# Six held-back products at a sweep's end, and a self-product moved one sweep earlier

### Which function is being tuned?

```python
e  = concat(pu * (du * x[:2048] @ W_u), pi * (di * x[2048:] @ W_i)) + x
h  = A @ (A.T @ e)                                  # sweeps 0 and 1
x1 = layernorm(x + layernorm(h) * gamma + beta + x)
y  = x1
for Wt, b in ((W0, b0), (W1, b1), (W2, b2)):        # sweeps 2, 3, 4
    y = ((A * A) @ y) @ Wt.T + b
x2 = layernorm(x1 + y)
x3 = layernorm(x2 + 1 - 0.1 * x2 - 0.01 * sum(x2 * (A @ x2), axis=1))   # sweep 5
neigh = (A @ x3) / (A.sum(axis=1) + 1)              # sweep 6
x4 = layernorm(x3 + concat(x3, neigh) @ L3_W.T)     # = x3 + x3 @ L3_W[:, :64].T + neigh @ L3_W[:, 64:].T
```

### What was edited?

In the last chunk of sweep 1 (k = 9), NEXT follows THIS by six blocks in place of two; all chunks and sweeps besides keep their lag. The transposes of x3, formerly in sweep 6 behind a chunk's first block, follow the projection one chunk after x3 is finished, in sweep 5 (the last one in the first chunk of sweep 6). They are copied out by ScalarE, formerly by VectorE. The product with the self weights is taken one chunk later again, into the bank `tr[1]`. VectorE adds it with x3 into the place where the result of sweep 6 will stand, before it finishes the chunk at hand, and in sweep 6 one addition from there replaces two.

```diff
+LAST_LAG = {1: 6}
...
-   later.append((at + LAG[s], dict(k=k, i=i, j=j, part=NEXT, ...)))
+   later.append((at + (LAST_LAG.get(s, LAG[s]) if k == NC - 1 else LAG[s]), dict(k=k, i=i, j=j, part=NEXT, ...)))
...
     # ScalarE, behind all squares
+            for c in range(NC):
+                act.wait_ge(x3_transposed, c + 1)
+                if c >= 1:
+                    act.wait_ge(self_projected, c)
+                nc.scalar.copy(x3T, tr[0][0:D, :]).then_inc(x3T_copied, 1)
...
     # TensorE, behind every block
-                if s == SWEEPS - 1 and THIS in first:
-                    if n > (SWEEPS - 1) * NC:
-                        pe.wait_ge(x3T_copied, n - (SWEEPS - 1) * NC)
-                    for q in range(TC):
-                        last = nc.tensor.transpose(tr[0][0:D, q * P:(q + 1) * P], feat[OPERAND[s]][:, st["I"] * TC + q, :], eye_sb[:])
-                    last.then_inc(x3_transposed, 1)
                 for m in project_after.get(k, []):
...
-                    if ms == SWEEPS - 1:
-                        mc = m - (SWEEPS - 1) * NC
-                        pe.wait_ge(x3T_copied, mc + 1)
+                    last.then_inc(projected, 1)
+                    if SELF_FIRST < m <= SELF_FIRST + NC:      # SELF_FIRST = 50
+                        c = m - SELF_FIRST - 1
+                        pe.wait_ge(x_ready, m)
+                        known = max(known, m)
+                        if c >= 1:
+                            pe.wait_ge(x3T_copied, c)
+                        for q in range(TC):
+                            last = nc.tensor.transpose(tr[0][0:D, q * P:(q + 1) * P],
+                                                       feat[OPERAND[SWEEPS - 1]][:, row_chunk(m - 1) * TC + q, :], eye_sb[:])
+                        last.then_inc(x3_transposed, 1)
+                    if SELF_FIRST + 1 < m <= SELF_FIRST + 1 + NC:
+                        c = m - SELF_FIRST - 2
+                        pe.wait_ge(x3T_copied, c + 1)
+                        if c >= 1:
+                            pe.wait_ge(self_added, c)
                         for q in range(TC):
                             for half in (slice(0, D), slice(D, P)):
-                                last = nc.tensor.matmul(nat[m % 2][half, 1, q, :], x3T[:, ...], w_sb[0:D, W_SELF, :], start=True, stop=True)
-                    last.then_inc(projected, 1)
+                                last = nc.tensor.matmul(tr[1][half, q * D:(q + 1) * D], x3T[:, ...], w_sb[0:D, W_SELF, :], start=True, stop=True)
+                        last.then_inc(self_projected, 1)
...
     # VectorE, finish(n) in sweep 6
                     link(V.tensor_tensor(h0[:], src, bcast4(rdeg[:, rows]), ALU.mult))
-                    link(V.tensor_tensor(h0[:], h0[:], nat[n % 2][:, 1], ALU.add))
-                    link(V.tensor_tensor(h0[:], h0[:], feat[RESIDUAL[s]][:, rows, :], ALU.add))
+                    link(V.tensor_tensor(h0[:], h0[:], dst, ALU.add))
...
     # VectorE, behind every block
-                if s == SWEEPS - 1 and ends[n, THIS][0] == k:
-                    ...
-                    V.tensor_copy(x3T, tr[0][0:D, :]).then_inc(x3T_copied, 1)
                 for m in project_after.get(k, []):
+                    if SELF_FIRST + 1 < m <= SELF_FIRST + 1 + NC:
+                        before = slice(row_chunk(m - 2) * TC, (row_chunk(m - 2) + 1) * TC)
+                        dve.wait_ge(self_projected, m - SELF_FIRST - 1)
+                        V.tensor_tensor(feat[OPERAND[SWEEPS]][:, before, :], tr[1][:, 0:TC * D]...,
+                                        feat[RESIDUAL[SWEEPS - 1]][:, before, :], ALU.add).then_inc(self_added, 1)
+                        dve.wait_ge(self_added, m - SELF_FIRST - 1)
                     finish(m)
```

More of the change, by code:

```diff
@@ L19 @@
 SWEEPS = 7
+SELF_FIRST = (SWEEPS - 2) * NC
 UP, DOWN = list(range(NC)), list(range(NC))[::-1]
@@ L153, in plan @@
                     if j in shared:
-                        later.append((at + LAG[s], dict(k=k, i=i, j=j, part=NEXT, source="slot", buf=own, squared=next_w)))
+                        later.append((at + (LAST_LAG.get(s, LAG[s]) if k == NC - 1 else LAG[s]), dict(k=k, i=i, j=j, part=NEXT, source="slot", buf=own, squared=next_w)))
                 while later and at >= later[0][0]:
@@ L313, in layers_kernel @@
         x3T_copied = sem("x3T_copied")
+        self_projected = sem("self_projected")
+        self_added = sem("self_added")
         dve_step = sem("dve_step")
@@ L517, in _ @@
                             last = nc.tensor.transpose(nat_halves[m % 2][:, q, :], rows_q, eye_sb[:])
-                    if ms == SWEEPS - 1:
-                        mc = m - (SWEEPS - 1) * NC
-                        pe.wait_ge(x3T_copied, mc + 1)
+                    last.then_inc(projected, 1)
[14 more added lines that the diff above has]
+                            pe.wait_ge(self_added, c)
                         for q in range(TC):
                             for half in (slice(0, D), slice(D, P)):
-                                last = nc.tensor.matmul(nat[m % 2][half, 1, q, :], x3T[:, q * P + half.start:q * P + half.stop],
+                                last = nc.tensor.matmul(tr[1][half, q * D:(q + 1) * D], x3T[:, q * P + half.start:q * P + half.stop],
                                                         w_sb[0:D, W_SELF, :], start=True, stop=True)
-                    last.then_inc(projected, 1)
+                        last.then_inc(self_projected, 1)
         @block.vector
@@ L658, in _ @@
                     ins.then_inc(partial_saved, 1)
-                if s == SWEEPS - 1 and ends[n, THIS][0] == k:
-                    c = n - (SWEEPS - 1) * NC
-                    dve.wait_ge(x3_transposed, c + 1)
-                    dve.wait_ge(projected, n)
-                    V.tensor_copy(x3T, tr[0][0:D, :]).then_inc(x3T_copied, 1)
-                for m in project_after.get(k, []):
+                for m in project_after.get(k, []):
+                    if SELF_FIRST + 1 < m <= SELF_FIRST + 1 + NC:
+                        before = slice(row_chunk(m - 2) * TC, (row_chunk(m - 2) + 1) * TC)
+                        dve.wait_ge(self_projected, m - SELF_FIRST - 1)
+                        V.tensor_tensor(feat[OPERAND[SWEEPS]][:, before, :], tr[1][:, 0:TC * D].rearrange("p (t d) -> p t d", t=TC),
+                                        feat[RESIDUAL[SWEEPS - 1]][:, before, :], ALU.add).then_inc(self_added, 1)
+                        dve.wait_ge(self_added, m - SELF_FIRST - 1)
                     finish(m)
```

### What does the profiler show before the change?

How to read it: one execution, slowest core, us unless ns; L and a number is a source line. 1 busy time by engine, 2 the same in 40 slices (tenths; PEclk the granted TensorE clock), 3 DMA queues, 4 the chain that set the end, 5 groups by cost and what they waited for, 6 DMA issues and landing times.

```text
span 1362.9 us, 14532 instructions
## 1 busy us (share of the span) xinstructions
PE 1325.4 (97%) x6128; PEld 518.2 (38%) x6128; DVE 500.1 (37%) x736; ACT 440.5 (32%) x341; POOL 50.6 (4%) x55
## 2 busy tenths in 40 slices
PE   7999999999999989999999999999999999999997
PEld 6333334333333323444334443333333344433333
DVE  4999877753233222110011100322112533223434
ACT  2110212111433575655466554455662000000000
POOL 0000000010000000000000000000000000000101
PEclk7999999999999999999999999999999899999999
DMA  9999999999999856878578877588869587869993
GB/s 382 422 421 420 421 421 421 421 421 421 421 421 388 296 182 226 298 263 284 193 283 294 286 253 257 199 282 280 295 223 352 179 277 267 283 220 400 419 421 122
DMA packets 65408, 433.97 MB, mean 318 GB/s; under 512 B 12224, under 2 KB 12608, under 8 KB 12736
## 3 DMA queue, kind: packets, MB, share of 16 engines
q1 hardware_dynamic: 60064, 431.73, 83.1%
q10 hardware_dynamic: 5280, 1.31, 0.4%
HBM read 431.71 MB, written 1.31 MB: 318 GB/s over the span
## 4 chain that ended last, share of the span: by engine, by line
PE 89%; DMA 6%; DVE 3%; issue 1%; POOL 1%; SPq 0%; POOLq 0%; DVEq 0%
PE acc L489 41%; PE acc_next L478 25%; PE acc_next L489 16%; DMA slot<-in_A_transposed 4%; DMA slot<-in_A_natural 2%; PE transposed L463 2%; PE nat L514 1%; PE nat L517 1%; POOL row_rstd L412 1%; PE nat L432 0%; PE nat L524 0%; PE transposed L499 0%; PE acc_next L424 0%; PE acc L432 0%; DMA par_sb<-in_par 0%
## 5 line engine op out<-in xcount | busy, mean ns | idle before, releaser
L489 PE MATMUL acc<-slot,features 128*64 128x512 f32 x2784 | 641.5, 600 | 12.9 <-DVE features L553 7.0
L396 ACT ACTIVATE slot<-slot 128x2048 f32<-128x2048 f32 x210 | 395.9, 1906 | 384.8 <-DMA slot<-in_A_transposed 169.2
L478 PE MATMUL acc_next<-slot,features 128*128 128x512 f32 x792 | 345.1, 594 | 0.0
L489 PEld LDWEIGHTS acc<-slot,features 128*64 128x64 f32 x2784 | 192.8, 138 | 389.2 <-issue 360.4
L489 PE MATMUL acc_next<-slot,features 128*64 128x512 f32 x1112 | 260.5, 593 | 0.0
L478 PEld LDWEIGHTS acc_next<-slot,features 128*128 128x128 f32 x792 | 148.8, 190 | 187.2 <-issue 182.6
L626 DVE TENSOR_REDUCE rowsums_then_x3T<-slot 128x4 f32<-128x2048 f32 x85 | 190.1, 2281 | 15.7 <-DMA slot<-in_A_natural 14.9
L637 DVE TENSOR_TENSOR acc_sb<-acc,partial 128x512 f32<-128x512 f32 x47 | 32.5, 692 | 439.1 <-issue 201.2
L489 PEld LDWEIGHTS acc_next<-slot,features 128*64 128x64 f32 x1112 | 78.3, 137 | 154.5 <-issue 152.2
L384 ACT ACTIVATE partial<-transposed 128x512 f32<-128x512 f32 x60 | 35.2, 593 | 205.3 <-PE transposed L463 205.3
L639 DVE COPY acc_sb<-acc 128x512 f32<-128x512 f32 x23 | 15.9, 692 | 228.8 <-PE acc L489 186.0
(11 more groups left out here) (62 smaller groups left out, 296.1 us busy)
## 6 DMA issues: line engine op xcount, KB each, us to landing
slot<-in_A_transposed SPq DMA_DIRECT2D x325, 1024.0 KB, 6.8
slot<-in_A_natural SPq DMA_DIRECT2D x85, 1024.0 KB, 26.5
out<-features ACTq DMA_DIRECT2D x10, 128.0 KB, 13.8
slot<-in_x SPq DMA_DIRECT2D x1, 1024.0 KB, 4.8
slot<-in_x SPq DMA_DIRECT2D x1, 256.0 KB, 5.2
weights_sb<-in_weights SPq DMA_DIRECT2D x2, 112.0 KB, 4.8
vectors_sb<-in_vecs SPq DMA_DIRECT2D x1, 160.0 KB, 4.3
eye_sb<-in_eye SPq DMA_DIRECT2D x1, 64.0 KB, 4.9
```

Source lines behind the costliest of these rows:

```text
L396: nc.scalar.activation(slot_sb[bufs[dst]["slot"]][:], source[:], ACT.Square).then_inc(squares_done, 1)
L478: last = nc.tensor.matmul(bank[:], feats[:, st["J"] * TC + q, low:low + 2, :].rearrange("p b d -> p (b d)"), a[:, q, :], start=NEXT in fir ...
L489: last = nc.tensor.matmul(bank[half, :], x_op[:, st["J"] * TC + q, :], a[:, q, :], start=part in first and q < 2, stop=ends_here and q >= 2)
```

### What were the times without the change?

| | before |
|---|---|
| median of 3 runs | 1366.13 us |
| the profiled execution's own time | 1364.98 us |
| its span in the profile | 1362.9 us |
| PE busy | 1325.4 us (97%) |
| DVE busy | 500.1 us (37%) |
| ACT busy | 440.5 us (32%) |
| chain that ended last | PE 89%, DMA 6%, DVE 3%, issue 1%, POOL 1% |
| DMA | 433.97 MB, 318 GB/s over the span |
| PE acc L489 waits for DVE features L553 | 7.0 us, 2 times, longest 5.8 us |
| PE nat L514 waits for DVE acc_sb L637 | 5.6 us, 4 times, longest 2.3 us |
| PE nat L517 waits for DVE acc_sb L637 | 3.3 us, once |

### Did it help?

The changed kernel takes 1354.97 us, the median of four runs (1354.23 to 1357.19), against 1366.21 us before (four runs, 1364.59 to 1367.06).

What follows compares the result with a forecast made beforehand. TensorE, busy 97% of the span, was taken to bound the kernel at both places of the change. 5.8 + 1.5 - 1.5 + 1.1 - 0.4 = 6.5 us less gave 1359.6 us, range 1356.8 to 1363.3 us.

Steps and rivals of the forecast that it cites:

- The pause at the start of sweep 2: Between sweeps 1 and 2 TensorE stands still 5.80 us; six products cover 10.3 us, so the whole wait should go.
- The price in slots: Sweep 1's last chunk: eight slots for nine off-diagonal blocks, so the last load starts late, new stall about 1.5 us.
- The slow stretch behind the pause: Start of sweep 2: 16 matmuls took 5.12 us against 3.60 us soon after; these 1.5 us should go too.
- The move of the self-product: Nine chunks' self-product goes to sweep 5: same TensorE work, 0.4 us of loss allowed in early sweep 5.
- the tail: Kernel's end: one self-product (about 0.6 us) and one addition (about 0.45 us) leave the last chain, 1.1 us.
- The way to end slower: Starved slots delay last block, then sweep 2's first loads and squares by 4 to 5 us: about 1369 us; slower 0.02.

### Why was the prediction wrong?

It said faster and was right in that, but it forecast 1359.6 us, in a range of 1356.8 to 1363.3, and the kernel took 1354.97 us. The gain of 11.2 us is made of 7.5 us by holding six products back (run alone: 1359.08 us against 1366.61) and 3.85 us by moving the self-product (run alone: 1362.76 us against the same 1366.61); the parts add up. Forecast were 5.8 us for the first part and 0.7 us for the second.

**The pause at the start of sweep 2: right.** It was said that 5.80 us of waiting for VectorE's layer norms would be covered by four more products of 1.72 us. The changed kernel has no pause there. This is the main cause of the measured outcome, 7.5 of the 11.2 us with the slow stretch behind it: a stall in which TensorE waited for a chain of small VectorE instructions was filled with products held back for it.

**The price in slots: right.** Eight slots for nine blocks were said to delay the last block's load by about 1.5 us. The trace shows a wait of 1.57 us, with the load starting when the first held product ends (487.36 and 487.38 us) and landing 4.9 us later.

**The slow stretch behind the pause: mis-sized.** Behind the pause the matmuls run at a lower clock for a while. What this costs was put at 1.5 us, from one trace. The four traces that have the pause show 1.5, 1.9, 2.6 and 2.9 us of it, with the granted clock at 1.2 GHz for part of the stretch. The whole term was then 5.8 + 2.2 - 1.6 = 6.4 us by the traces' mean, and 7.5 us (5.9 to 10.0) by the times; what makes up the other 1.1 us, if it is real, stays open.

**The move of the self-product: this step failed.** It was said that TensorE does the same work in sweep 5, so that nine chunks are neutral, less 0.4 us, and only the tail gains 1.1 us: 0.7 us in all. The move alone measured 3.85 us (2.3 to 4.8). The tail gained what was said (from the last projection to the end 8.73 us before, 7.65 after). The nine chunks were not neutral: two things made them cheaper, and one took a part back.

- VectorE's share was left out of the sum, though the waits for it were on the page. In sweep 6 TensorE waits for VectorE's copy of the sums in the chunks with few blocks (2.29 and 0.57 us), and the change takes a copy and an addition off VectorE. With nothing but the copy given to ScalarE, in the kernel before, sweep 6 got 2.8 us shorter and the kernel 2.3 us faster (1.1 to 3.3). 1.2 us of that is waiting; 1.5 us is the clock, which fell to its lower level behind the pause of 2.29 us (0.66 in the mean of 1285 to 1290 us) and did not behind one of 1.67 us. In the changed kernel the two pauses are 1.91 and 0.20 us, with full speed behind them: 0.7 us less waiting and again 1.5 us by the clock.
- The same work has another price in another place. In sweep 6 the transposes and the product cost 1.47 us a chunk (five blocks and a projection take 10.52 us with them, 9.05 us without), in sweep 5 about 1.05 to 1.2 us. For all chunks, an estimate from differences between traces, with pauses, clock and waits for loads taken out, is 13.6 us in sweep 6 and 11.6 us where the change puts it, 2.0 us less. Behind the unlike kind of matmul a weight load stays visible: in sweep 6 ahead of the transposes and again ahead of the projection, 0.14 to 0.16 us each. With the transposes merely put last, the price fell to 1.32 us. Between two of sweep 5's 128-column products it was 1.14 us. With the work put one block away from the chunk's own transposes, sweeps 5 and 6 took only 0.6 us more. What of the price belongs to which neighbour is read from single spots of the traces and was not isolated.
- Against this stands a new cost. With TensorE faster, the end of sweep 6 reaches the loads: 1.64 us of waits that were not there before, 2.1 us counted from start to start. With the self-work left out altogether they grew to 3.0 us (4.3 from start to start), and sweep 6 got shorter by 0.9 us where 3.1 us of work had gone. Where products wait for one load each they start 2.57 us apart, where a product needs 1.72 us; 1 MB in 2.57 us works out as 408 GB/s.

Together: 2.0 us by the place, 0.7 by the waits for VectorE and 1.5 by the clock, less 2.1 for the loads, are 2.1 us for the nine chunks, where 0.4 us of loss was forecast; with the tail 3.2 us, inside the interval of 2.3 to 4.8. The profiled executions before and after differ by 4.4 us there (sweep 5 is 7.3 us longer, sweep 6 10.6 us and the tail 1.1 us shorter). The other 1.2 us is luck and no effect of the move: in the trace of the kernel before, sweep 5 took 175.3 us, and with nothing but the products held back 174.1 us, with a longer time at the lower clock behind the same pause of 3.27 us (8.8 us against 7.6 us from the end of the pause to the next chunk's transposes).

**The way to end slower did not come.** It was that the starved slots delay the last block and then sweep 2's first loads and squares by 4 to 5 us, for about 1369 us in all. Sweep 2's first loads and squares were not late: from its first projection to sweep 5 both kernels take 537.5 us.

### What carries over to other kernels?

Fill a stall with work held back for it, and count the buffers which the held work keeps: here four more products covered 5.8 us and cost 1.6 us of a late load. A piece of work that is moved has to be priced in both places and on every engine that touches it; what it costs at the old place includes waits of others for the engine that it loads. Take the cost of a wait from start to start of the products around it, since a wait shown as 0.63 us cost 0.85 us. Price a pause with what follows it, and read that from more than one trace, since the slow stretch behind the same pause differs by a factor of two.

### What did the runs show of the hardware?

How the clock answers to a pause of middle length differs from one execution to another. A pause of 1.92 us in sweep 4, the same to 0.01 us in all eight traces, was followed by a lower granted clock in three of them (0.97 in the mean of 850 to 900 us, 1.00 in the others), and those three took 539.2 us for sweeps 2 to 4 where the others took 537.5. The third value from the right is the mean granted clock of the stretch, in the kernel with the hold-back alone and then in the changed kernel:

```profile
850.00:900.00 50.00, 48.08 (x274) 17.20 (x272) 15.85 (x34) 22.41 (x13) 3.02 (x3) 0.97 0.67 232
```

```profile
850.00:900.00 50.00, 48.08 (x294) 17.48 (x292) 16.41 (x36) 23.48 (x14) 3.02 (x3) 1.00 0.70 241
```

In sweep 6 the pauses of 1.67 to 1.92 us were followed by full speed in five traces of five, those of 2.29 us (twice) and 2.79 us by 1.5 to 1.7 us of loss in three of three, and the pause of 5.8 us by 1.5 to 2.9 us in four of four. But length alone does not decide: the pause of 3.27 us in sweep 5 was followed by a lower granted clock in seven traces of eight and by full speed in that of the kernel with the transposes last (1.00 in the mean of 1060 to 1075 us, 0.78 in the kernel before).
